# Layer norm of a graph layer's rows: blocks of y transposed and measured instead of multiplied by a centring matrix

## What was changed

Blocks of up to 128 rows of y are transposed on TensorE with the identity. VectorE takes mean and variance of each transposed block (`bn_stats`, `bn_aggr`). For ranges 0 and 1 GpSimd makes rstd = (variance + eps)^(-1/2) and shift = -mean * rstd, ScalarE makes rstd * y + shift in one operation per block and issues the stores from its own queue. For the last range ScalarE takes the square root, VectorE the reciprocal and the scaling, and SyncE's queue stores; there y is made in two pieces of 128 rows, and block 1 goes to the PSUM bank of `ps_h`. `row_blocks`, `row_parts` and the splits of the units are as before. The new semaphores are left out below.

```diff
--- before.py
+++ after.py
@@ -210,8 +210,14 @@
 SUM_END = [1, 2]
-NORM_END = [4, 8]
+MEASURE_END = [3]
+SCALE_END = [(5, 6)]
+LAST = len(RANGES) - 1
+assert LAST == 2 and RANGES[LAST][1] % P == 0 and all(rows % P for _, rows in RANGES[:LAST])
 def group_words(g):
@@ -267,11 +273,13 @@
         w_user_res = sb("w_user_res", [P, D])
         eps_col = sb("eps_col", [P, 1])
         ident = sb("ident", [P, P])
-        centre = sb("centre", [P, P])
         y = sb("y", [P, ROWS])
         q_max = max(len(row_blocks(s)) for s in range(len(RANGES)))
-        squares = sb("squares", [P, q_max, D])
-        sum_sq = sb("sum_sq", [P, len(RANGES), q_max])
+        stats = sb("stats", [P, len(RANGES), q_max, 6])
+        moments = sb("moments", [P, len(RANGES), q_max, 2])
+        shift = sb("shift", [P, len(RANGES), q_max])
+        minus_mean = sb("minus_mean", [P, len(RANGES), q_max])
+        minus_half = sb("minus_half", [P, q_max])
         std = sb("std", [P, len(RANGES), q_max])
         rstd = sb("rstd", [P, len(RANGES), q_max])
         warm = sb("warm", [P, WARM_COLS], mybir.dt.bfloat16)
...
@@ -316,6 +329,15 @@
         def split_of(part, u):
             return part[0:UNITS[u].parts, SPLIT_AT[u]:SPLIT_AT[u] + UNITS[u].words]
+        def turned(s, k, n):
+            return ps_h[k][0:n, 0, :] if s == LAST and k else ps_y[s][0:n, k, :]
+        def blocks_up_to(s):
+            return sum(len(row_blocks(r)) for r in range(s))
         @block.sync
         def _(sp):
@@ -358,31 +380,39 @@
                     sp.dma_start(user_side[:, :], user_consts).then_inc(user_side_loaded, 16)
                 load_chunk(c)
-            stores = 0
-            for s, (first, rows) in enumerate(RANGES):
-                sp.wait_ge(o_ready, s + 1)
-                whole = rows // P
-                sp.dma_start(out[first:first + whole * P, :].rearrange("(q p) d -> p q d", p=P),
-                             o[:, s, 0:whole, :]).then_inc(out_stored, 16)
-                stores += 1
-                if rows % P:
-                    sp.dma_start(out[first + whole * P:first + rows, :], o[0:rows % P, s, whole, :]
-                                 ).then_inc(out_stored, 16)
-                    stores += 1
-            sp.wait_ge(out_stored, 16 * stores)
+            first, rows = RANGES[LAST]
+            sp.wait_ge(last_o_ready, len(row_blocks(LAST)))
+            sp.dma_start(out[first:first + rows, :].rearrange("(q p) d -> p q d", p=P), o[:, LAST, 0:rows // P, :]
+                         ).then_inc(out_stored, 16)
+            sp.wait_ge(out_stored, 16 * (1 + 2 * LAST))
         @block.gpsimd
         def _(pool):
-            nc.gpsimd.memset(ident[:, :], 0.0)
-            nc.gpsimd.memset(centre[:, :], -1.0 / D).then_inc(consts_zero, 1)
+            nc.gpsimd.memset(minus_half[:, :], -0.5)
+            nc.gpsimd.memset(ident[:, :], 0.0).then_inc(consts_zero, 1)
             pool.wait_ge(consts_zero, 1)
             nc.gpsimd.affine_select(out=ident[:, :], in_=ident[:, :], compare_op=ALU.not_equal, fill=1.0,
-                                    base=0, pattern=[[-1, P]], channel_multiplier=1)
-            nc.gpsimd.affine_select(out=centre[:, :], in_=centre[:, :], compare_op=ALU.not_equal, fill=1.0 - 1.0 / D,
                                     base=0, pattern=[[-1, P]], channel_multiplier=1).then_inc(consts_ready, 1)
+            for s in range(LAST):
+                pool.wait_ge(moments_ready, blocks_up_to(s + 1))
+                for q0, q1, n in row_parts(s):
+                    nc.gpsimd.tensor_scalar(minus_mean[0:n, s, q0:q1], moments[0:n, s, q0:q1, 0], -1.0, None, ALU.mult)
+                    last = nc.gpsimd.tensor_scalar(std[0:n, s, q0:q1], moments[0:n, s, q0:q1, 1], EPS, None, ALU.add)
+                last.then_inc(variance_ready, 1)
+                pool.wait_ge(variance_ready, s + 1)
+                for q0, q1, n in row_parts(s):
+                    last = nc.gpsimd.tensor_tensor(rstd[0:n, s, q0:q1], std[0:n, s, q0:q1], minus_half[0:n, q0:q1],
+                                                   ALU.pow)
+                last.then_inc(rstd_ready, 1)
+                pool.wait_ge(rstd_ready, s + 1)
+                for q0, q1, n in row_parts(s):
+                    last = nc.gpsimd.tensor_tensor(shift[0:n, s, q0:q1], minus_mean[0:n, s, q0:q1],
+                                                   rstd[0:n, s, q0:q1], ALU.mult)
+                last.then_inc(shift_ready, 1)
         @block.tensor
         def _(pe):
@@ -436,15 +466,14 @@
                     nc.tensor.matmul(acc[s][:, 0:rows], w_user_res[:, :], x_t[:, first:first + rows],
                                      start=False, stop=False)
-            def centre_rows(s):
+            def turn(s):
                 pe.wait_ge(consts_ready, 1)
-                pe.wait_ge(y_ready, s + 1)
-                for q, n in row_blocks(s):
+                for k, (q, n) in enumerate(row_blocks(s)):
                     at = RANGES[s][0] + q
-                    last = nc.tensor.matmul(ps_y[s][0:n, q // P, :], y[:, at:at + n], centre[:, :],
-                                            start=True, stop=True)
-                last.then_inc(y_centred, 1)
+                    pe.wait_ge(y_ready, s + (k if s == LAST else 0) + 1)
+                    nc.tensor.transpose(turned(s, k, n), y[:, at:at + n], ident[:, :]).then_inc(y_turned, 1)
             pe.wait_ge(warm_ready, 1)
@@ -465,8 +494,8 @@
                 sum_unit(u)
                 for s in range(len(RANGES) - 1):
                     if u == min(LAST_UNIT[s] + SUM_END[s], LAST_UNIT[s + 1]):
-                        centre_rows(s)
-            centre_rows(len(RANGES) - 1)
+                        turn(s)
+            turn(LAST)
         @block.scalar
         def _(act):
@@ -491,19 +520,30 @@
                     act.wait_ge(unit_used, SPLIT_BEFORE[u] + 1)
                 nc.scalar.copy(split_of(adj_hi, u), raw_of(UNITS[u])).then_inc(hi_ready, 1)
-            def spread(s):
-                act.wait_ge(y_centred, s + 1)
-                for q, n in row_blocks(s):
-                    last = nc.scalar.activation(squares[0:n, q // P, :], ps_y[s][0:n, q // P, :], ACT.Square,
-                                                accum_out=sum_sq[0:n, s, q // P:q // P + 1])
-                last.then_inc(sum_sq_ready, 1)
-                act.wait_ge(sum_sq_ready, s + 1)
-                for q0, q1, n in row_parts(s):
-                    last = nc.scalar.activation(std[0:n, s, q0:q1], sum_sq[0:n, s, q0:q1], ACT.Sqrt,
-                                                bias=eps_col[0:n, 0:1], scale=1.0 / D)
-                last.then_inc(std_ready, 1)
+            def deviation():
+                act.wait_ge(moments_ready, blocks_up_to(LAST + 1))
+                blocks = len(row_blocks(LAST))
+                nc.scalar.activation(std[:, LAST, 0:blocks], moments[:, LAST, 0:blocks, 1], ACT.Sqrt,
+                                     bias=eps_col[:, 0:1], scale=1.0).then_inc(std_ready, 1)
+            def scale_rows(s, ks):
+                act.wait_ge(shift_ready, s + 1)
+                for k in ks:
+                    n = row_blocks(s)[k][1]
+                    nc.scalar.activation(o[0:n, s, k, :], turned(s, k, n), ACT.Identity,
+                                         bias=shift[0:n, s, k:k + 1], scale=rstd[0:n, s, k:k + 1]).then_inc(o_ready, 1)
+            def store(s):
+                first, rows = RANGES[s]
+                whole = rows // P
+                act.wait_ge(o_ready, blocks_up_to(s + 1))
+                act.dma_start(out[first:first + whole * P, :].rearrange("(q p) d -> p q d", p=P),
+                              o[:, s, 0:whole, :]).then_inc(out_stored, 16)
+                act.dma_start(out[first + whole * P:first + rows, :], o[0:rows % P, s, whole, :]
+                              ).then_inc(out_stored, 16)
             act.dma_start(item_side[:, :], item_consts).then_inc(item_side_loaded, 16)
             words = sum(group_words(g) for g in range(ITEM_PIECES[0][1]))
@@ -522,10 +562,16 @@
                 h_split(H_IN[c][-1])
             for u in TAIL_UNITS:
                 split(u)
-                for s in range(len(RANGES) - 1):
-                    if u == min(LAST_UNIT[s] + NORM_END[s], LAST_UNIT[s + 1]):
-                        spread(s)
-            spread(len(RANGES) - 1)
+                for s in range(len(SCALE_END)):
+                    if u == LAST_UNIT[s] + SCALE_END[s][0]:
+                        scale_rows(s, [0, 1])
+                    if u == LAST_UNIT[s] + SCALE_END[s][1]:
+                        scale_rows(s, [2, 3])
+                        store(s)
+            scale_rows(1, [0, 1])
+            deviation()
+            scale_rows(1, [2, 3])
+            store(1)
         @block.vector
         def _(dve):
@@ -561,21 +607,30 @@
                 first, rows = RANGES[s]
                 dve.wait_ge(unit_used, LAST_UNIT[s] + 1)
```

(51 more changed lines are left out.)

## The computation

```python
def _layernorm(x, axis=-1, eps=1e-05):
    m = jnp.mean(x, axis=axis, keepdims=True)
    v = jnp.var(x, axis=axis, keepdims=True)
    return (x - m) / jnp.sqrt(v + eps)

h = item_feat @ W_item.T + b_item
b = x @ W_user.T + b_user
out = _layernorm(x + relu(adj @ h + b))
```

## The kernel as it stood

| | before |
|---|---|
| time, median of 2 runs | 185.72 us (185.70 to 185.74) |
| time of the profiled execution | 185.19 us |
| its span on the slowest core | 183.4 us (181.0 to 183.4 over the cores) |
| PE busy | 168.0 us, 92% |
| VectorE (DVE) busy | 141.4 us, 77% |
| ScalarE (ACT) busy | 111.4 us, 61% |
| GpSimd (POOL) busy | 1.1 us, 1% |
| chain that ended last | DMA 47%, PE 44%, ACT 3%, DVE 3%, issue 1% |

### Its profile

One profiled execution on the slowest core, in us unless ns is written; L12 is line 12 of the kernel. 1 busy time (PEld: TensorE's weight loads), 2 busy tenths in 40 slices (PEclk: granted clock), 3 DMA queues, 4 the chain that ended last, 5 costly groups with the idle time before them and its releaser, 6 DMA issues.

```text
span 183.4 us, 2393 instructions; the slowest of 8 cores (181.0 to 183.4 us)
## 1 busy us (share of the span) xinstructions
PE 168.0 (92%) x900; PEld 141.8 (77%) x900; DVE 141.4 (77%) x145; ACT 111.4 (61%) x135; POOL 1.1 (1%) x8
## 2 busy tenths in 40 slices
PE   5389999997999999999979999977999999999981
PEld 1268979785789888978858888966888888787981
DVE  0067897967687979868958988956889897889961
ACT  3037492728583858285367947645766775689822
POOL 2000000000000000000000000000000000000000
PEclk9996999999999999999999999999999999999997
DMA  5999999999999999999999999999999999999111
GB/s 181 260 292 359 338 336 333 338 343 361 326 348 336 347 335 352 290 327 343 339 336 338 343 353 335 334 348 350 336 333 336 341 339 330 300 340 350 63 55 31
DMA packets 11587, 56.75 MB, mean 309 GB/s; under 512 B 1222, under 2 KB 2728, under 8 KB 6840
## 3 DMA queue, kind: packets, MB, share of 16 engines
q1 hardware_dynamic: 11288, 56.33, 91.4%
q10 hardware_dynamic: 288, 0.27, 0.5%
HBM read 55.96 MB, written 0.64 MB: 309 GB/s over the span
## 4 chain that ended last, share of the span: by engine, by line
DMA 47%; PE 44%; ACT 3%; DVE 3%; issue 1%; ACTq 0%; SPq 0%
DMA raw<-adj_t 43%; PE acc L424 37%; PE ps_h L403 4%; DMA items<-item_t 4%; ACT adj_hi L492 3%; DVE adj_lo L556 2%; PE ps_y L445 1%; PE acc L436 1%; DVE h_sum L540 1%; ACT squares L498 0%; DVE y L564 0%; DVE o L577 0%; ACT h_hi L481 0%; ACTq L508 0%; SPq L331 0%
## 5 line engine op out<-in xcount | busy, mean ns | idle before, releaser
L556 DVE TENSOR_TENSOR adj_lo<-raw,adj_hi 128x1250 fp32r<-128x1250 f32 (+4 forms) x87 | 113.5, 1336 | 17.7 <-ACT adj_hi L492 17.4
L492 ACT CAST adj_hi<-raw 128x1250 fp32r<-128x1250 f32 (+4 forms) x87 | 96.2, 1139 | 47.7 <-DMA raw<-adj_t 47.2
L424 PE MATMUL acc<-adj_hi,h_lo 128*128 128x496 f32 (+3 forms) x237 | 61.9, 364 | 4.2 <-ACT adj_hi L492 4.1
L424 PE MATMUL acc<-adj_lo,h_hi 128*128 128x496 f32 (+3 forms) x237 | 60.4, 358 | 0.2
L424 PE MATMUL acc<-adj_hi,h_hi 128*128 128x496 f32 (+3 forms) x237 | 59.7, 355 | 0.0
L424 PEld LDWEIGHTS acc<-adj_hi,h_lo 128*128 128x128 f32 (+1 forms) x237 | 40.0, 191 | 11.2 <-issue 5.3
L424 PEld LDWEIGHTS acc<-adj_lo,h_hi 128*128 128x128 f32 (+1 forms) x237 | 39.6, 189 | 8.7 <-DVE adj_lo L556 3.3
L424 PEld LDWEIGHTS acc<-adj_hi,h_hi 128*128 128x128 f32 (+1 forms) x237 | 40.2, 191 | 5.9
L403 PE MATMUL ps_h<-item_side,items 128*128 128x128 f32 (+1 forms) x158 | 22.8, 294 | 5.2 <-DMA items<-item_t 5.2
L403 PEld LDWEIGHTS ps_h<-item_side,items 128*128 128x128 f32 (+1 forms) x158 | 20.8, 205 | 7.6 <-issue 5.8
L540 DVE TENSOR_TENSOR h_sum<-ps_h,item_side 128x512 f32<-128x512 f32 (+2 forms) x21 | 13.8, 656 | 14.6 <-PE ps_h L403 14.5
(11 more groups left out here) (16 smaller groups left out, 8.5 us busy)
## 6 DMA issues: line engine op xcount, KB each, us to landing
raw<-adj_t SPq DMA_DIRECT2D x36, 1024.0 KB, 26.4
items<-item_t SPq DMA_DIRECT2D x8, 512.0 KB, 26.2
raw<-adj_t SPq DMA_DIRECT2D x8, 256.0 KB, 16.0
raw<-adj_t SPq DMA_DIRECT2D x2, 992.0 KB, 23.3
raw<-adj_t SPq DMA_DIRECT2D x4, 496.0 KB, 23.6
raw<-adj_t SPq DMA_DIRECT2D x2, 784.0 KB, 28.5
raw<-adj_t SPq DMA_DIRECT2D x2, 640.0 KB, 7.1
raw<-adj_t SPq DMA_DIRECT2D x1, 1183.0 KB, 29.1
```

The lines of the kernel that those rows point to most:

```text
L424: last = nc.tensor.matmul(acc[s][:, 0:rows], weights[0:unit.parts, h_slot, unit.b0 + b, :], moving[0:unit.parts, at:at + rows], start=not ...
L492: nc.scalar.copy(split_of(adj_hi, u), raw_of(UNITS[u])).then_inc(hi_ready, 1)
L556: nc.vector.tensor_tensor(split_of(adj_lo, u), raw_of(UNITS[u]), split_of(adj_hi, u).bitcast(FP32), ALU.subtract).then_inc(lo_ready, 1)
```

## Measured

The edit cost 4.8% of the run time.

The changed kernel takes 194.49 us (median of 11 runs, 193.51 to 196.36) against 185.72 us (10 runs): 1.0485 times, 95% interval 1.0445 to 1.0525. It is 9 us slower. The profiled run has a span of 193.4 us on core 6 (190.1 to 193.4 over the cores).

A forecast was written before the change was run, and what follows sets the result against it. TensorE's accumulation was taken to lead until 178.18 us, then the chain through y to the store at 181.20. Minus 0.3 us in the chain and plus 0.2 from late stores meant no real change: 185.6 us, range 184.4 to 187.2.

The forecast's parts named there:

- GpSimd's price: GpSimd, range 1 near the end: eight small operations at 0.14 us mean, about 1.2 us together.
- The rival: ScalarE waits in order for GpSimd's shift of range 0, TensorE starves about 2 us: 187.8 us; slower by over 2%: 0.06.
- The last range: End of kernel: two y, transpose, statistics, Sqrt, reciprocal and two scalings, estimated at 2.7 us against 3.0.
- Late stores of range 1: End of kernel: ScalarE's two stores end close to VectorE's, near 181 us; plus 0.2 us.
- The scalings: ScalarE: eight scalings of the same size as the ten dropped squares of 274 ns.
- The store issues: ScalarE gets four; the two at the kernel's end finish close to VectorE's store, near 181 us.
- The transposes: TensorE: replace the 2.9 us centring product; about 1 us less ahead of the end if one pass suffices, otherwise nothing.
- VectorE's measuring of four blocks: VectorE, after its last residues of adj: four bn_stats (about 0.21 us each) and four bn_aggr, estimated at 1.6 us.

## Review

### Why the prediction was wrong

The prediction was 185.6 us, no real change; measured were 194.49 us.

**Main cause.** GpSimd's chain of eight small operations from moments (mean and variance) to shift takes 4.8 us beside VectorE, and ScalarE, which must round the next units of adj, stands in order behind it. TensorE starves (3.47 us at one wait, on every core) and then runs at half its clock for a while (granted clock 0.54 over 5 us). With only the wait for range 0's result taken away, all work left in place and range 0 unnormalised, the kernel took 188.71 us in place of 194.49, and TensorE's last sums began on the median core when they did in the kernel before (177.0 and 177.1 us). With range 1's wait away too it took 186.83 us. By the ratios (1.0485, 1.0174, 1.0078 of 185.7 us) 5.8 us are range 0's wait, 1.8 us range 1's, and 1.4 us something else. About 1 us of that rest went when range 0's stores, which ScalarE issues between two units of adj, were moved to SyncE's queue as well: the ratio was then 1.0022 (0.9992 to 1.0052), no measurable difference to the kernel before. The interval without that move, 1.0051 to 1.0106, only just touches this one.

**The step that failed: GpSimd's price.** The prediction's sum had no term for ScalarE's wait for range 0's shift; it priced eight operations by the mean of GpSimd's eight rows before, 0.14 us, as 1.2 us together. Those rows were memsets and selects at the very start, with VectorE nearly idle. Alone, a scalar operation here takes 0.24 us, a power 0.72 us, and each result needs a handover: 3.1 us. Beside VectorE's residues of adj, each a subtraction of two tensors in SBUF, it took 4.8 us. With ScalarE's scalings of range 0 placed later the residues ran without a break, and it took 7.2 us on seven cores and 8.4 us on the eighth; that kernel took 191.42 us. The price was about a quarter of the truth.

**The rival had the mechanism, not the size.** The prediction named exactly this path as the strongest way to slower, ScalarE waiting in order for range 0's shift and TensorE starving, but gave it 2 us of starving and 187.8 us (185.6 and 2 would be 187.6). It missed the length of the chain, the half clock after the wait, and that the same chain stands before the last Sqrt as well.

**The last range.** It was put at 2.7 us from y to the store, against 3.0 before. With nobody waiting for GpSimd it measured 2.87 (before, 2.99); in the kernel after it was 4.41, because ScalarE's Sqrt stood behind scalings that wait for range 1's shift. The estimate held only for a ScalarE that is free. Late stores of range 1 were put at 0.2 us more. With nobody waiting for GpSimd the time from TensorE's last sums to the end was still 0.7 us longer than before (6.34 and 5.65 us), all of it behind the issue of the last range's store. Range 1's two stores now leave beside that one, no longer 4 us ahead of it; that this is the reason is not shown.

**ScalarE's work.** The scalings were called the same size as the squares. They take 456 ns each where a square took 274 (and its accumulator read about 0.2 us more). Small beside the wait. The store issues were priced only at the end of the kernel; those of range 0, between two units of adj, cost TensorE 0.3 to 1.0 us on every core where nobody waited for GpSimd.

**What was right.** The transposes are cheaper: four blocks take 0.63 us where the centring product took 1.13, so about 1 us of TensorE's time went for ranges 0 and 1. VectorE's measuring of four blocks takes 1.1 to 1.2 us, under the 1.6 us estimated. No kernel here was measurably faster than the one before for it.

**What stays open.** Why issuing range 0's second store held ScalarE's queue for 0.64 us in the kernel after, and for 1.50 and 1.38 us in the kernels without the wait for range 0 and without both waits, was not settled (each on the run's slowest core). A kernel with GpSimd's operations on VectorE gave no time, so the runs say what the wait costs, not what the best kernel of this kind would take.

### What to carry to other kernels

An idle engine is not a cheap one: before work moves to GpSimd, price the whole chain of operations and handovers from a trace in which the other engines are busy, not from its idle rows. Then ask which engine waits for the result in order, and what else that engine has to feed. When such a wait starves TensorE, add the time at the lower clock that follows to the idle time itself.

### What the runs showed of the hardware

GpSimd's time depends on what VectorE does. The same operation, 128x3 fp32 by a constant, took 0.24 us on all eight cores with VectorE idle, and 1.08 us on all eight cores of the changed kernel, where it met a residue. With ScalarE's scalings placed later, and residues back to back, it took 1.08 us on seven cores and 4.39 us on one. It ended about 0.1 us behind the end of a residue each time: the first on the seven cores, the fourth on the other. Why it got in after one residue on most cores and after four on one is not settled. The Trainium skill, GPSIMD Engine Reference, "Specifications", says that GpSimd shares its SBUF interfaces with VectorE and contends with VectorE instructions that have two inputs in SBUF; the residues are such instructions, and these numbers agree with it. The cost was one-sided here: a residue of 992 columns took 1.16 to 1.19 us with GpSimd held up beside it, against 1.18 to 1.19 us in the kernel before.

TensorE's clock fell after a wait of 3.47 us in the changed kernel (granted clock 0.54 from 175 to 180 us), after one of 3.32 us where VectorE was held idle for GpSimd (0.74 from 170 to 175 us) and after one of 1.99 us with the scalings later (0.76 from 175 to 180 us); after waits of 1.16 and 1.02 us, without the waits for GpSimd, it stayed at 1.00. The length of the wait does not decide it alone: on another core of the run with VectorE held idle it stayed at 1.00 from 160 to 180 us, through a wait of 3.31 us, while it fell on the seven others after waits of 3.07 to 3.54 us.
